# Attention on Trainium2: each long TensorE piece of a slot cut in two, one part beside each score pair

## The chip, the cores and the metric

The kernel runs on one core of one Trainium2 chip. The time is that of one execution on the device, in microseconds (us), from the first to the last instruction with what the runtime adds around them. The chip's engines run independently and meet in semaphores: TensorE (PE: matmuls; PEld: its weight loads), VectorE (DVE), ScalarE (ACT), GpSimd (POOL), and SyncE (SP), which here only starts DMA transfers.

## The reference, cut to what matters

The network has two layers on x of 4 batches x 512 tokens x 256 features, float32. It runs ffn, attention, ffn with the weights of layer 0, then the same with those of layer 1; a layer norm stands ahead of each block, whose result is added to x. The attention (16 heads of 16 features):

```python
q, k, v = proj(Wq, bq), proj(Wk, bk), proj(Wv, bv)      # layer 1: W plus a rank-16 update
scores = einsum('bhqd,bhkd->bhqk', q, k) / sqrt(16)
# layer 0 only: scores += slope[h] * position of key; causal mask
attn = softmax(scores, axis=-1)
ctx = einsum('bhqk,bhkd->bhqd', attn, v)
return ctx @ Wo + bo
```

The feed-forward blocks (a mixture of 8 experts and a shared expert) are not touched.

## The kernel before, in words

One attention phase (`attention_phase`) is one program for each engine, written out in one fixed order. It works through 4 batches `b`; a batch is 4 groups `g` of 4 heads, numbered through as `m = 4b + g`; a group is 8 **slots**, so a batch is 32 slots `t`. A slot handles one block `k` of 128 keys for two of the group's heads (`u = t % 8`, `k = u // 2`).

In each slot TensorE makes two **score pairs**. A pair is one matmul of `max_scores` (queries as rows, for the row maxima of the group that comes next, 4 slots ahead, `LAG`) and one of `scores` (keys as rows, with the maxima already folded in); one uses rows 0 to 63 of the array and the other rows 64 to 127. VectorE takes the maxima (`take_max`), ScalarE the exponentials (`exps`), which write `probs`. `max_scores` and all other results for VectorE go around a ring of 3 PSUM banks (`banks`; `use(unit)` waits until unit - 3 has been taken), `scores` around another 3 (`ps_scores`). In layer 0 (causal) short matmuls `scores_masked` follow, and rows that are masked anyway are left out (pieces of 512, 384, 256, 128 columns for k = 0 to 3).

Beside the pairs TensorE has **long pieces**:
- `attend(m, k)` (L1290): the sum over a block of keys, 4 heads side by side in 32 columns of the array each, plain float32, in odd slots t for slots t-3 and t-2. All k of a group add up in the one bank `ps_o`. ScalarE copies that bank to `heads` (`keep_heads(m - 1)`, behind the exponentials of slot 2 of group m), and `attend(m, 0)` in slot 3 waits for that copy (`heads_kept`).
- `spread_den` (L1315): the denominators, in slot 3 of each group; ScalarE inverts them (`invert_den`), GpSimd multiplies (`make_context`).
- `output` (L1323) for the batch before, in slots 7 and 9; `project` and `project_v` (L68 to L70) for the next batch, in slots 8, 10, 16, 18 and 24, 26. A `project` is split by ScalarE (`split_hi`) and VectorE (`split_lo`) and copied by DMA (`stack_rows`) into the rows from which the scores are made.
- `turn_max` (L1299) in slot 4: it transposes the maxima of the next group. ScalarE (`keep_max`), VectorE (`split_max`, L1535, in slot 5) and four transfers of SP (`stack_max`, L1147) bring them into `q_stack`, and the first `scores` of the next group waits for them (`max_stacked`).

VectorE also does the layer norm of a later batch: `stats` at slot 7 and `normalise` at slot 9 (L95, L124); `ln.turn` transposes it on TensorE at slots 13 and 15.

## Time and profile before

| | |
|---|---|
| time, median of 3 runs | 1722.87 us (1718.9 to 1726.45) |
| the profiled execution: its own time, its span | 1719.89 us, 1718.1 us |
| busy: PE, PEld, DVE, ACT, POOL | 1427.3, 1030.9, 1011.0, 766.4, 353.6 us |
| mean granted TensorE clock (1 is 2.4 GHz, 0.5 is 1.2 GHz) | 0.906 |
| slots of layer 0's attention | from 296.7 to about 582 us |
| slots of layer 1's attention | from 1146.7 to about 1439 us |

A row of the timeline is: start in the span, duration, engine, line, operation, out<-in, shape, how many instructions are merged in it, and in brackets how long the engine sat idle before it and who ended that. Matmuls overlap and their ends are modelled: how long a piece holds TensorE is read from its start to the start of the next piece, not from its duration. Plain float32 matmuls leave two records each. A row of busy time in a stretch is: from and to, length, then busy us (and instructions) of PE, PEld, DVE, ACT, POOL, the granted clock, the DMA engines' busy share, GB/s.

### The profile page before, as it was taken

The page shows a single profiled execution, that of the slowest core. Times are in us where ns is not written, and L with a number is a line of the kernel's source. Part 1 is how long each engine was busy: PE and PEld are TensorE (multiplying, and loading weights), DVE is VectorE, ACT ScalarE, POOL GpSimd, SP SyncE. Part 2 cuts the span into 40 slices and gives each one's busy share as a digit, 9 for nine tenths or more (in the row PEclk, how much of TensorE's full clock was granted, in tenths as well). Part 3 has the DMA queues.
Part 4 walks back from the last instruction along what each step waited for, and adds up shares of the span by engine and source line. Part 5 has one row for each costly group of instructions (what it writes and reads, how often), then busy time and mean ns, then how long its engine had stood idle before and what let it go on. Part 6 is the DMA issues. An engine that isn't in the chain of part 4 may idle for free. (4 is left out here: it accounts for less than half of the span.)

```text
span 1718.1 us, 27379 instructions
## 1 busy us (share of the span) xinstructions
PE 1427.3 (83%) x8396; PEld 1030.9 (60%) x8396; DVE 1011.0 (59%) x2620; ACT 766.4 (45%) x1439; POOL 353.6 (21%) x328
## 2 busy tenths in 40 slices
PE   4689956999999866998688998779899888789897
PEld 2479944444444455997566988533434333678896
DVE  5765545656554176655676645477667652775454
ACT  3444432545454443544443544226565664444442
POOL 0411342210110023133221132220110100221133
PEclk9899986889998888999799999769999997899999
DMA  5425426505220133452331452355132201332443
GB/s 179 142 90 158 148 88 113 75 7 75 37 41 2 55 115 108 142 175 83 118 131 56 136 176 89 78 60 75 27 50 39 38 2 47 122 98 83 151 148 117
DMA packets 107417, 157.75 MB, mean 92 GB/s; under 512 B 17232, under 2 KB 77920, under 8 KB 107280
## 3 DMA queue, kind: packets, MB, share of 16 engines
q1 hardware_dynamic: 93008, 121.90, 28.2%
q0 software_dynamic: 14272, 34.10, 6.2%
q8 instruction: 77, 1.26, 0.3%
q14 instruction: 60, 0.49, 0.1%
HBM read 75.59 MB, written 54.53 MB: 76 GB/s over the span
## 5 line engine op out<-in xcount | busy, mean ns | idle before, releaser
L1446 ACT ACTIVATE a_probs<-pair_b 128x512 f32<-128x512 f32 (+3 forms) x512 | 234.3, 514 | 170.2 <-PE pair_b L1276 98.8
L398 POOL DMA_INDIRECT sorted_x<-rows,f_idx x128 | 131.9, 1030 | 453.3 <-DVE f_idx L778 419.2
L1269 PE MATMUL pair_b<-a_q_stack,a_k_stack 64*128 64x512 f32 (+3 forms) x512 | 191.6, 450 | 22.7 <-DMA a_q_stack<-a_max_lo 12.7
L410 POOL DMA_INDIRECT f_arena<-sorted_y,f_y_idx x128 | 123.0, 961 | 299.3 <-issue 174.1
L1256 PE MATMUL pair_a<-a_k_stack,a_q_stack 62*128 62x512 f32 (+3 forms) x334 | 148.1, 475 | 17.7 <-DVEq L1518 12.1
L68 PE MATMUL pair_a<-f_ws_hi,f_hid_hi 128*128 128x256 f32 x288 | 93.0, 323 | 65.4 <-DVE x L845 24.8
L1199 POOL TENSOR_TENSOR a_context<-a_heads,a_rden 128x512 f32<-128x512 f32 x32 | 40.8, 1276 | 501.3 <-ACT a_rden L1460 501.3
L68 PE MATMUL pair_b<-f_wr_hi,f_xt_hi 128*128 x384 | 135.8, 354 | 0.0
L1290 PE MATMUL bank<-a_probs,a_v_one 128*32 128x512 f32 (+3 forms) x1024 | 127.9, 575 | 5.3 <-ACT a_heads L1453 5.3
L641 ACT ACTIVATE f_hid_hi<-f_hid 128x512 fp32r<-128x512 f32 x72 | 45.5, 631 | 186.5 <-DVE f_hid L827 186.5
L70 PE MATMUL pair_b<-f_wr_hi,f_xt_lo 128*128 x384 | 127.4, 332 | 0.0
L69 PE MATMUL pair_b<-f_wr_lo,f_xt_hi 128*128 x384 | 127.1, 331 | 0.0
L1531 DVE TENSOR_REDUCE a_neg_max<-pair_a 128x1 f32<-128x512 f32 x170 | 110.1, 678 | 27.5 <-PE pair_a L1256 26.3
L68 PE MATMUL pair_b<-x_hi,f_ws_hi 128*128 128x512 f32 x288 | 121.7, 423 | 2.0 <-DVE f_ws_lo L865 2.0
L1269 PEld LDWEIGHTS pair_b<-a_q_stack,a_k_stack 64*128 64x128 f32 x512 | 84.1, 196 | 64.9 <-ACT a_probs L1446 40.5
L1256 PEld LDWEIGHTS pair_a<-a_k_stack,a_q_stack 62*128 62x128 f32 x334 | 63.9, 202 | 94.7 <-issue 37.0
L68 PE MATMUL pair_a<-f_wr_hi,f_hid_hi 88*128 x384 | 116.6, 304 | 4.3 <-ACT f_hid L693 4.3
L69 PE MATMUL pair_b<-x_lo,f_ws_hi 128*128 128x512 f32 x288 | 116.9, 406 | 0.0
L70 PE MATMUL pair_b<-x_hi,f_ws_lo 128*128 128x512 f32 x288 | 115.7, 402 | 0.0
L70 PE MATMUL pair_a<-f_wr_hi,f_hid_lo 88*128 x384 | 108.2, 282 | 0.0
L69 PE MATMUL pair_a<-f_wr_lo,f_hid_hi 88*128 x384 | 107.9, 281 | 0.0
L922 DVE TENSOR_TENSOR f_xt_lo<-misc,f_xt_hi 128x512 fp32r<-128x512 f32 x96 | 66.2, 689 | 66.1 <-ACT f_xt_hi L675 65.6
(248 smaller groups left out, 3452.4 us busy)
## 6 DMA issues: line engine op xcount, KB each, us to landing
f_arena<-sorted_x SPq DMA_DIRECT2D x192, 128.0 KB, 2.1
sorted_y<-f_hid SPq DMA_DIRECT2D x96, 256.0 KB, 2.1
f_arena<-in_routed SPq DMA_DIRECT2D x32, 608.0 KB, 3.9
sorted_x<-zero SPq DMA_DIRECT2D x64, 128.0 KB, 1.7
a_q_stack<-a_qk_hi SPq DMA_DIRECT2D x64, 128.0 KB, 4.2
a_k_stack<-a_qk_hi SPq DMA_DIRECT2D x64, 128.0 KB, 4.6
f_arena<-in_shared SPq DMA_DIRECT2D x18, 384.0 KB, 3.9
a_q_stack<-a_qk_lo SPq DMA_DIRECT2D x32, 128.0 KB, 5.1
```

The costliest lines, as they stand in the source:

```text
L68: pe.matmul(out, w_hi, x_hi, start=start, stop=False, skip_group_check=skip)
L69: pe.matmul(out, w_hi, x_lo, start=False, stop=False, skip_group_check=skip)
L70: return pe.matmul(out, w_lo, x_hi, start=False, stop=stop, skip_group_check=skip)
L398: pool.indirect_dma_start(out=sh.sorted_x[k // HB], out_offset=bass.IndirectOffsetOnAxis(ap=idx[:, s, k:k + 1], axis=0), in_=sh.rows[:, c ...
L410: pool.indirect_dma_start(out=got[:, k % GOT, s], out_offset=None, in_=sh.sorted_y[h], in_offset=bass.IndirectOffsetOnAxis(ap=y_idx[:, s, ...
L641: act.activation(hid_hi[:, k % 2], hid[:, k % 2], ACT.Copy).then_inc(hid_hi_made, 1)
L922: dve.tensor_tensor(xt_lo[:, i % 2], sh.misc[:], xt_hi[:, i % 2].bitcast(F32), ALU.subtract).then_inc(xlo_made, 1)
L1256: pe.matmul(out[:, 0:end], stack[0][rows, b % 2, 2 * g + pair, q * P:(q + 1) * P], stack[1][rows, b % 2, 2 * g + pair, 0:end], start=True, ...
L1269: ins = pe.matmul(ps_scores[n % RING][:, lo:S], stack[1][rows, b % 2, 2 * g + pair, k * P:(k + 1) * P], stack[0][rows, b % 2, 2 * g + pair ...
L1290: ins = pe.matmul(ps_o[32 * j:32 * (j + 1), lo:S], v_one[:, b % 2, k, HG * g + j], probs[:, (2 * k + j % 2) % PROBS, j // 2, lo:S], start= ...
L1446: act.activation(probs[:, u % PROBS, half, lo:S], ps_scores[n % RING][:, lo:S], ACT.Exp, scale=float(HD) ** -0.5).then_inc(b_taken, 1)
L1531: dve.tensor_reduce(out, got, AX.X, ALU.max, negate=True).then_inc(a_taken, 1)
```

## The change

Each long piece is made in two parts. Part 0 stands ahead of the first score pair of its slot, part 1 between the two pairs. `attend` and `spread_den` are cut by columns (halves), `project` by its two blocks of features, `project_v` by token tiles. `output` becomes four pieces of one tile each, in slots 6, 8, 10, 12, each with two groups of heads per part, and goes to a bank of 256 columns; the projections move to slots 14, 16, 18, 20. So odd slots have `attend` and even ones have the others. The denominators' two halves stand ahead of and behind the second pair of slot 3. ScalarE and VectorE take their work in the new order; `stack_rows` stands one group later in SP's queue. The layer norm keeps slots 7 and 9. Nothing is computed differently.

```diff
-PROJECT_SLOTS = (8, 10, 16, 18)
+OUT_SLOTS = (6, 8, 10, 12)
+PROJECT_SLOTS = (14, 16, 18, 20)
 V_SLOTS = (24, 26)
-OUT_SLOTS = (7, 9)
+STAT_SLOT, ROWS_SLOT = 7, 9
 LN_SLOTS = (13, 15)
...
-                def attend(m, k):
+                def attend(m, k, part):
 
                     b, g = m // G, m % G
-                    pe.wait_ge(b_taken, score_unit(m, 2 * k + 1, 0) + 1)
-                    if k == 0:
-                        if g == 0:
-                            pe.wait_ge(a_taken, v_unit(b) + 1)
-                        if m > 0:
-                            pe.wait_ge(heads_kept, m)
-                    lo = q_start(k)
+                    if part == 0:
+                        pe.wait_ge(b_taken, score_unit(m, 2 * k + 1, 0) + 1)
+                        if k == 0:
+                            if g == 0:
+                                pe.wait_ge(a_taken, v_unit(b) + 1)
+                            if m > 0:
+                                pe.wait_ge(heads_kept, m)
+                    width = (S - q_start(k)) // 2
+                    lo = q_start(k) + part * width
                     for j in range(HG):
-                        ins = pe.matmul(ps_o[32 * j:32 * (j + 1), lo:S], v_one[:, b % 2, k, HG * g + j],
-                                        probs[:, (2 * k + j % 2) % PROBS, j // 2, lo:S], start=(k == 0),
-                                        stop=(k == TT - 1), tile_position=(0, 32 * j), skip_group_check=True)
-                    ins.then_inc(pv_made, 1)
+                        ins = pe.matmul(ps_o[32 * j:32 * (j + 1), lo:lo + width], v_one[:, b % 2, k, HG * g + j],
+                                        probs[:, (2 * k + j % 2) % PROBS, j // 2, lo:lo + width],
+                                        start=(k == 0 and part == 0), stop=(k == TT - 1), tile_position=(0, 32 * j),
+                                        skip_group_check=True)
+                    if part == 1:
+                        ins.then_inc(pv_made, 1)
...
+                def beside(b, t, part):
+
+                    if t % 2:
+                        n = TT * G * b + (t - 3) // 2
+                        if n >= 0:
+                            attend(n // TT, n % TT, part)
+                    elif b > 0 and t in OUT_SLOTS:
+                        output(other_unit(b, t), b - 1, OUT_SLOTS.index(t), part)
+                    elif b < B - 1 and t in PROJECT_SLOTS:
+                        project(other_unit(b, t), b + 1, PROJECT_SLOTS.index(t), part)
+                    elif b < B - 1 and t in V_SLOTS:
+                        project_v(other_unit(b, t), b + 1, V_SLOTS.index(t), part)
...
-                        if others_at(b, t):
-                            if t in OUT_SLOTS:
-                                output(unit, b - 1, OUT_SLOTS.index(t))
-                            elif t in PROJECT_SLOTS:
-                                project(unit, b + 1, PROJECT_SLOTS.index(t))
-                            else:
-                                project_v(unit, b + 1, V_SLOTS.index(t))
-                            unit += 1
+                        dens = t % 8 == 3 and m > 0
+                        beside(b, t, 0)
+
+                        m2, n = G * b + (t + LAG) // 8 + 1, (t + LAG) % 8
                         if t < last_slot(b):
-
-                            m2, n = G * b + (t + LAG) // 8 + 1, (t + LAG) % 8
                             max_rows(m2, n)
                             max_scores(unit, m2, n, 0)
-                            scores(m, u, 1)
-                            scores(m, u, 0)
-                            max_scores(unit + 1, m2, n, 1)
-                        else:
-                            scores(m, u, 1)
-                            scores(m, u, 0)
+                        scores(m, u, 1)
                         if causal:
                             scores_masked(m, u, 1)
+                        beside(b, t, 1)
+                        if dens:
+                            misc_free(m + 1, m - 1, norms_before(b, t))
+                            spread_den(m - 1, 0)
+                        scores(m, u, 0)
+                        if t < last_slot(b):
+                            max_scores(unit + 1 + others_at(b, t), m2, n, 1)
+                        if causal:
                             scores_masked(m, u, 0)
-                        if t % 2 and TT * G * b + (t - 3) // 2 >= 0:
-                            n = TT * G * b + (t - 3) // 2
-                            attend(n // TT, n % TT)
-                        if t % 8 == 3 and m > 0:
-                            misc_free(m + 1, m - 1, norms_before(b, t))
-                            spread_den(m - 1)
+                        if dens:
+                            spread_den(m - 1, 1)
...
+                        exps(m, t % 8, 1)
                         if b < B - 1 and t in PROJECT_SLOTS:
-                            split_hi(unit_at(b, t), b + 1, PROJECT_SLOTS.index(t))
-                        exps(m, t % 8)
+                            split_hi(other_unit(b, t), b + 1, PROJECT_SLOTS.index(t))
+                        exps(m, t % 8, 0)
                         if t % 8 == 2 and m > 0:
                             keep_heads(m - 1)
                         if t % 8 == 3 and m > 0:
                             invert_den(m - 1)
...
+                        if b < B - 1 and t == STAT_SLOT:
+                            ln.stats(dve, (b + 2) % B, b + 2)
+                        if b < B - 1 and t == ROWS_SLOT:
+                            ln.normalise(dve, (b + 2) % B, b + 2)
+                        m2, n = G * b + (t + LAG) // 8 + 1, (t + LAG) % 8
+                        if t < last_slot(b):
+                            take_max(unit, m2, n, 0)
                         if t % 8 == LAG + 1 and t <= last_slot(b) + 1:
                             split_max(m + 1)
-                        if b < B - 1 and t == OUT_SLOTS[0]:
-                            ln.stats(dve, (b + 2) % B, b + 2)
-                        if b < B - 1 and t == OUT_SLOTS[1]:
-                            ln.normalise(dve, (b + 2) % B, b + 2)
-                        if others_at(b, t):
-                            if t in OUT_SLOTS:
-                                add_output(unit, b - 1, OUT_SLOTS.index(t))
-                            elif t in PROJECT_SLOTS:
-                                split_lo(unit, b + 1, PROJECT_SLOTS.index(t))
-                            else:
-                                keep_v(unit, b + 1, V_SLOTS.index(t))
-                            unit += 1
+                        if b > 0 and t in OUT_SLOTS:
+                            add_output(other_unit(b, t), b - 1, OUT_SLOTS.index(t))
+                        elif b < B - 1 and t in PROJECT_SLOTS:
+                            split_lo(other_unit(b, t), b + 1, PROJECT_SLOTS.index(t))
+                        elif b < B - 1 and t in V_SLOTS:
+                            keep_v(other_unit(b, t), b + 1, V_SLOTS.index(t))
                         if t < last_slot(b):
-                            take_max(unit, G * b + (t + LAG) // 8 + 1, (t + LAG) % 8)
+                            take_max(unit + 1 + others_at(b, t), m2, n, 1)
```

How the order moves on TensorE in slots 18 and 19 of layer 1's last batch, in which no output or projection stands. `a_neg_max` and the stacks are named above; L1256 is `max_scores`, L1269 `scores`, L1290 `attend`, L1315 `spread_den`. Before:

```order
L1256 MATMUL pair_a<-a_k_stack,a_q_stack 128x512
L1269 MATMUL pair_b<-a_q_stack,a_k_stack 128x512 x2
L1256 MATMUL pair_b<-a_k_stack,a_q_stack 128x512
L1256 MATMUL pair_a<-a_k_stack,a_q_stack 128x512
L1269 MATMUL pair_b<-a_q_stack,a_k_stack 128x512 x2
L1256 MATMUL pair_a<-a_k_stack,a_q_stack 128x512
L1290 MATMUL bank<-a_probs,a_v_one 32x512 x4
L1315 MATMUL misc<-a_heads,a_den_sel 128x512
```

After (the lines are now L1262, L1275, L1298 and L1326); the first `max_scores` of the piece belongs to slot 17:

```order
L1262 MATMUL pair_a<-a_k_stack,a_q_stack 128x512 x2
L1275 MATMUL pair_b<-a_q_stack,a_k_stack 128x512 x2
L1262 MATMUL pair_b<-a_k_stack,a_q_stack 128x512
L1298 MATMUL bank<-a_probs,a_v_one 32x256 x4
L1262 MATMUL pair_a<-a_k_stack,a_q_stack 128x512
L1275 MATMUL pair_b<-a_q_stack,a_k_stack 128x512
L1298 MATMUL bank<-a_probs,a_v_one 32x256 x4
L1326 MATMUL misc<-a_heads,a_den_sel 128x256
L1275 MATMUL pair_b<-a_q_stack,a_k_stack 128x512
L1262 MATMUL pair_a<-a_k_stack,a_q_stack 128x512
L1326 MATMUL misc<-a_heads,a_den_sel 128x256
```

`attend` of slot 19, which waits for `heads_kept`, stood behind both pairs of its slot, and its first half now follows slot 18's second pair directly. The denominators (misc<-a_heads) are cut around the second pair.

VectorE in slots 7 and 8 of a batch of layer 1 (L1531, now L1553: `take_max`; L1555, now L1577: `add_output`; L95, now L96: `stats`). Before:

```order
L95 BN_STATS ln_st<-x 128x6 x4
L98 BN_AGGR ln_mv<-ln_st 128x2 x4
L1555 TENSOR_TENSOR x<-pair_a,x 128x512
L1531 TENSOR_REDUCE a_neg_max<-pair_b 128x1
L1531 TENSOR_REDUCE a_neg_max<-pair_a 128x1
```

After, from slot 7 on, with `normalise` (L115 to L125) in slot 9:

```order
L96 BN_STATS ln_st<-x 128x6 x4
L99 BN_AGGR ln_mv<-ln_st 128x2 x4
L1553 TENSOR_REDUCE a_neg_max<-pair_b 128x1
L1553 TENSOR_REDUCE a_neg_max<-pair_a 128x1 x2
L1577 TENSOR_TENSOR x<-pair_b,x 128x256
L1553 TENSOR_REDUCE a_neg_max<-pair_a 128x1
L115 TENSOR_TENSOR ln_u<-ln_r 128x4
L117 SCALAR_TENSOR_TENSOR ln_u<-ln_mv,ln_u 128x4
L120 TENSOR_SCALAR ln_u<-ln_u 128x4
L122 TENSOR_TENSOR ln_r<-ln_u,ln_r 128x4
L125 TENSOR_SCALAR rows<-x,ln_mv,ln_r 128x256 x4
L1553 TENSOR_REDUCE a_neg_max<-pair_a 128x1
```

The layer norm's long work stays where it was, but the `output` that stood on TensorE beside it is spread over four slots.

## Rows read from the trace of the kernel before

**Rows 1.** Busy time in stretches: a full batch of layer 0, one of layer 1

```profile
364.08:438.36 74.28, 68.81 (x432) 34.96 (x433) 41.29 (x158) 36.86 (x88) 7.41 (x5) 0.93 0.32 44
1214.77:1290.99 76.22, 68.58 (x369) 30.95 (x369) 52.54 (x95) 45.76 (x88) 7.45 (x5) 1.00 0.29 43
```

**Rows 2.** TensorE timeline, last group of a batch of layer 1, into the next

```profile
1284.75 0.60 PE L1299 MATMUL misc<-identity,a_neg_max 128*4 128x128 f32 x4
1285.27 0.50 PE L1256 MATMUL pair_b<-a_k_stack,a_q_stack 62*128 62x512 f32 x1
...
1290.99 0.50 PE L1269 MATMUL pair_b<-a_q_stack,a_k_stack 64*128 64x512 f32 x2
...
1294.00 0.39 PE L1269 MATMUL pair_b<-a_q_stack,a_k_stack 64*128 64x512 f32 x1
...
1296.01 1.07 PE L1290 MATMUL bank<-a_probs,a_v_one 128*32 128x512 f32 x8 [0.57 <-ACT a_heads L1453]
1297.00 1.13 PE L1315 MATMUL misc<-a_heads,a_den_sel 128*128 128x512 f32 x2
1298.06 0.50 PE L1256 MATMUL pair_a<-a_k_stack,a_q_stack 62*128 62x512 f32 x1
...
1298.86 0.60 PE L1299 MATMUL misc<-identity,a_neg_max 128*4 128x128 f32 x4
```

**Rows 3.** ScalarE timeline there: exponentials of slot 2, the copy to heads

```profile
1294.29 1.09 ACT L1446 ACTIVATE a_probs<-pair_b 128x512 f32<-128x512 f32 x2 [0.64 <-PE pair_b L1269]
1295.26 0.60 ACT L1453 ACTIVATE a_heads<-bank 128x512 f32<-128x512 f32 x1
```

**Rows 4.** TensorE timeline, slots 7 to 9 of a batch of layer 1

```profile
1226.61 3.72 PE L1323 MATMUL pair_a<-a_wo,a_context 128*128 128x256 f32 x16
1230.26 0.50 PE L1256 MATMUL pair_b<-a_k_stack,a_q_stack 62*128 62x512 f32 x1
...
1230.93 1.06 PE L1290 MATMUL bank<-a_probs,a_v_one 128*32 128x512 f32 x8
1231.92 0.50 PE L68 MATMUL pair_a<-x_hi,a_wqk_hi 128*128 128x512 f32 x1
...
1233.51 0.50 PE L1256 MATMUL pair_b<-a_k_stack,a_q_stack 62*128 62x512 f32 x1
...
1235.20 3.72 PE L1323 MATMUL pair_a<-a_wo,a_context 128*128 128x256 f32 x16 [0.95 <-DVEq L1518]
```

**Rows 5.** VectorE timeline there: a maximum, the layer norm

```profile
1227.08 0.67 DVE L1531 TENSOR_REDUCE a_neg_max<-pair_a 128x1 f32<-128x512 f32 x1
1227.68 1.38 DVE L95 BATCH_NORM_STATS2 ln_st<-x 128x6 f32<-128x256 f32 x4
1229.09 0.38 DVE L98 BATCH_NORM_AGGREGATE ln_mv<-ln_st 128x2 f32<-128x6 f32 x4
...
1236.44 0.15 DVE L114 TENSOR_TENSOR ln_u<-ln_r 128x4 f32<-128x4 f32 x1
...
1237.22 1.38 DVE L124 TENSOR_SCALAR rows<-x,ln_mv,ln_r 128x256 f32<-128x256 f32 x4
```

**Rows 6.** TensorE timeline of layer 0: two masks, a short sum, then a projection

```profile
390.61 0.28 PE L1276 MATMUL pair_b<-a_mask 128*128 128x128 bf16 x2
390.83 0.42 PE L1290 MATMUL bank<-a_probs,a_v_one 128*32 128x128 f32 x8
391.18 0.50 PE L68 MATMUL pair_a<-x_hi,a_wqk_hi 128*128 128x512 f32 x1
```

**Rows 7.** TensorE timeline of layer 0, at the change of batches

```profile
438.36 0.50 PE L1269 MATMUL pair_b<-a_q_stack,a_k_stack 64*128 64x512 f32 x2 [0.77 <-DMA a_q_stack<-a_max_lo]
...
444.60 1.87 PE L1290 MATMUL bank<-a_probs,a_v_one 128*32 128x512 f32 x8
```

**Rows 8.** Busy time and granted clock of a stretch there

```profile
440.00:444.00 4.00, 4.00 (x22) 1.76 (x22) 2.36 (x9) 2.45 (x6) 0.00 (x0) 0.50 0.00 0
```

**Rows 9.** The page's DMA issues: count, KB each, median us to landing

```profile
a_q_stack<-a_qk_lo SPq DMA_DIRECT2D x32, 128.0 KB, 5.1
```

More of the change, by code:

```diff
@@ L1308, in misc_free, with spread_den @@
                     pe.wait_ge(ln.lo, KT * ln.done + norms)
-                def spread_den(m):
-                    pe.wait_ge(heads_kept, m + 1)
-                    if m == 0:
-                        pe.wait_ge(o_loaded, 48)
-                    pe.matmul(misc[:], den_sel[:], heads[:], start=True, stop=True).then_inc(den_made, 1)
-                def output(unit, b, half):
-                    out = use(unit)
-                    for g in range(G):
-                        pe.wait_ge(context_made, G * b + g + 1)
-                        for q in range(2):
-                            rows = slice((2 * half + q) * P, (2 * half + q + 1) * P)
-                            ins = pe.matmul(out[:, q * D:(q + 1) * D], context[:, g, rows], wo[:, g],
-                                            start=(g == 0 and q == 0), stop=(g == G - 1), skip_group_check=True)
-                    ins.then_inc(a_full, 1)
+                def spread_den(m, part):
+                    if part == 0:
+                        pe.wait_ge(heads_kept, m + 1)
+                        if m == 0:
+                            pe.wait_ge(o_loaded, 48)
+                    c = slice(part * S // 2, (part + 1) * S // 2)
+                    ins = pe.matmul(misc[:, c], den_sel[:], heads[:, c], start=True, stop=True)
+                    if part == 1:
+                        ins.then_inc(den_made, 1)
@@ new lines, in output @@
+                def output(unit, b, q, part):
+                    if part == 0:
+                        use(unit)
+                    for g in range(2 * part, 2 * part + 2):
+                        pe.wait_ge(context_made, G * b + g + 1)
+                        ins = pe.matmul(banks[unit % RING][:, 0:D], context[:, g, q * P:(q + 1) * P], wo[:, g],
+                                        start=(g == 0), stop=(g == G - 1))
+                    if part == 1:
+                        ins.then_inc(a_full, 1)
@@ L1343, in _ @@
                 for n in range(2 * KT):
-                    project(unit, 0, n)
+                    for part in range(2):
+                        project(unit, 0, n, part)
                     unit += 1
@@ L1347, in _ @@
                 for half in range(2):
-                    project_v(unit, 0, half)
+                    for part in range(2):
+                        project_v(unit, 0, half, part)
                     unit += 1
@@ L1402, in _ @@
                             ln.turn(pe, misc, b + 2, LN_SLOTS.index(t))
-                attend(G * B - 1, TT - 1)
+                for part in range(2):
+                    attend(G * B - 1, TT - 1, part)
                 misc_free(G * B, G * B - 1, KT * (B + 1))
-                spread_den(G * B - 1)
-                for half in range(2):
-                    output(out_unit(B - 1, half), B - 1, half)
+                for part in range(2):
+                    spread_den(G * B - 1, part)
+                for q in range(TT):
+                    for part in range(2):
+                        output(out_unit(B - 1, q), B - 1, q, part)
             @block.scalar
@@ L1601, in _ @@
                                 ln.split_lo(dve, misc, b + 2, LN_SLOTS.index(t - 1))
[L1602 to L1603 removed]
+                for q in range(TT):
+                    add_output(out_unit(B - 1, q), B - 1, q)
 def program(nc, dram, out, phases):
```

98 lines of the change are left out of this document (49 added, 49 removed).

## The prediction, made before the changed kernel ran

> **What bounds the kernel now.** I read the page first. TensorE is busy over most of the span, and the change touches only the two attention phases, about 285 and 293 us of it (the table of times). Next I read the busy time in one full batch of each. Both last 74 to 76 us, with VectorE busy 41 and 53 us, ScalarE 37 and 46 us [rows 1]. No engine but TensorE is near full, and TensorE's 69 us overstate it, because ends are modelled. So I read the timeline by starts, which gives what each piece really holds: a score pair 0.335 us (two in 0.67), a sum of 512 columns 0.99 us, `spread_den` 1.06, `output` 3.65, `project` 1.59 [rows 2, 4], `turn_max` 0.52 [rows 2].
>
> A full batch of layer 1 is then 64 pairs (21.4), 16 sums (16.0), 4 denominators (4.2), 4 `turn_max` (2.1), 2 outputs (7.3), 4 projections (6.4), 2 `project_v` and 2 layer-norm transposes (I take 1.6 and 0.6 each: 4.4). That is 61.8 us of work in 76.2, so 14.4 us of waits. In layer 0 a slot's two pairs and two masks hold about 0.83 us (the masks 0.22 of it [rows 6]); a sum holds 0.35 us at 128 columns [rows 6] and 0.99 at 512, so about 0.14 + 0.21 per 128 columns. The batch is again 61.8 us of work (26.6 for 32 slots, 10.8 for 16 sums, the rest as above) in 74.3, so 12.5 us of waits and slow clock.
>
> Two loops set these waits. One is a chain. From `turn_max` of one group to the first scores of the next pass 6.24 us (1284.75 to 1290.99), over ScalarE, VectorE and four transfers [rows 2]; from there to the next `turn_max` 7.87 us. The other is the ring of three banks: after a `project`, TensorE stands 0.95 us until VectorE's reads free one [rows 4].
>
> **The change, part by part.** All sums are per full batch.
>
> *More starts, +5.4 us (1 to 5.5).* A sum of no columns would still hold 0.14 us by the line above, so 16 sums in halves add 2.2. `project` holds 1.59 us for 6 matmuls that stand 0.23 apart inside it, so it has 0.2 of its own; I take 0.2 for each full-array piece: 4 for denominators, 4 + 2 for projections, 6 for outputs (8 parts instead of 2), 3.2 in all. Score pairs hold 0.335 us even one behind the other, so they pay for a change of piece already. In layer 0 the masks no longer stand together: 0 to 0.1 us a slot, I take 1.6. The low end is the case in which a part's start hides in the loads of weights.
>
> *The copy to `heads`, +5.2 us (2.4 to 7.6).* `attend(m, 0)` waits for it. Before, both pairs of slot 3 stood ahead of it and TensorE still sat 0.57 us [rows 2]. From slot 2's last scores (1294.00) to the sum (1296.01) are 2.01 us: 0.29 to the first exponential, two of them until 1295.26, the copy 0.60, 0.15 to the start [rows 2, 3]. The exponentials and the copy don't move. In the new order TensorE comes to the wait 0.335 us behind slot 2's last pair, so it sits 2.01 - 0.34 = 1.67 us where slot 2 has no piece (group 0), and 0.49 less, 1.2, where a piece between the pairs has let one exponential run earlier (groups 1 to 3). Mean 1.3, four times. Behind the waiting instruction stand both score pairs, so ScalarE and VectorE get nothing either. Bounds: 0.6 as now, 1.9 with ScalarE late as well.
>
> *The layer norm on VectorE, +2.0 us (0 to 3.4).* `stats` takes 1.38 us and its aggregation 0.38, `normalise` 0.78 for four short steps and 1.38 [rows 5]. They were covered by 3.65 us of `output`. Now a piece of 1.8 to 2.2 us stands on TensorE's odd slot (two halves of a sum and two pairs: 1.8), and the next even slot's piece needs the bank of that slot's first maximum: 0.3 + 0.6 + 1.8 + 0.6 = 3.3 us after slot 6's last pair, where TensorE comes after 2.15. That is a wait of 1.1, and 1.5 for `normalise`: 2.6 if nothing else waits there, I take 2.0. VectorE's maxima queue behind it.
>
> *Waits that go, -11.4 us in layer 1 (-8 to -13), -9.4 in layer 0 (-6 to -10.5).* Long pieces no longer empty the engines behind them, and VectorE reads a maximum ahead of `split_max`. Of layer 1's 14.4 us I keep 2.0 for the chain and 1.0 for `split_lo`. The chain does not shorten: in group 3, with nothing in slots 4 to 7, TensorE would reach the next group 5.0 us behind `turn_max`, and the scores come no earlier than 6.24. Of layer 0's 12.5 I keep 0.5 for the chain and 2.5 for `split_lo`.
>
> *At nothing.* The projections that come later: `max_scores` of slot 20 needs the copies of slot 16's `project`. The last of its six transfers is issued about 1.5 us (two splits) and 5 x 0.6 behind it and needs some 5 us more, by the median of 5.1 to landing [rows 9]: about 9 us at most, while TensorE makes its second pair, two sums, a projection, a denominator, the pairs of three slots and the wait above, 8.6 us. If that cover is short, 1 to 3 us a batch are lost. `make_context` waits for slot 12 instead of 9; its next reader is in slot 18. Smaller `add_output` saves VectorE time where it isn't short.
>
> **Sum.** Layer 1: 5.4 + 5.2 + 2.0 - 11.4 = +1.2 a batch. Layer 0: 5.4 + 1.6 + 5.2 + 2.0 - 9.4 = +4.8. Each phase has two full batches; the first has no outputs, the last no projections, layer norm or late maxima, and I count these two as one: 3 x 1.2 + 3 x 4.8 = +18 us. On the profiled execution's 1719.9 us that is **1738 us**; the median of the runs shown is 3 us above that execution, inside their spread. The bounds: with the low ends, layer 1 gives 1 + 2.4 - 13 = -9.6 and layer 0 -7.1 a batch, which is -50 in all; I don't think all low ends come together, and go to about a third of it, 1704. With the high ends (5.5 + 7.6 + 3.4 - 8 = +8.5, and 5.5 + 3.2 + 7.6 + 3.4 - 6 = +13.7) it is +67, 1787; I go to 1768.
>
> **Rivals.**
> - *The interleaving pays* (0.25). The mechanism is the one of the waits that go, with the copy to `heads` costing no more than now: if pieces in slot 2 and ScalarE running ahead bring the wait down to 0.6 us, and VectorE's layer norm finds the ring full, a batch gains 5.4 + 2.4 - 11.4 = -3.6 in layer 1 and -2 in layer 0, -17 us: 1703. It decides at a wait for the copy of about 0.55 us: with the layer norm free, layer 1 breaks even at 1.5. For it speaks ScalarE's 46 of 76 us; against it that the 2.01 us are a chain of latencies and not a queue.
> - *The clock falls* (0.12). In layer 0, TensorE sat 0.77 us for the maxima and had short pieces around it, and in the next stretch the granted clock was 0.50, with a sum taking 1.87 us instead of 1.07 [rows 7, 8, 2]; some 7 us at 1.2 GHz, which cost about 2.5. The new waits are longer and come in each of 31 groups. If 18 of them bring it about: +45, 1783. Against it: layer 1 was granted 1.00 throughout the batch with 0.57 and 0.95 us of idling [rows 1, 2, 4]. The Trainium skill (TensorE: Matmul & The Clock Gate, "A second HAM failure mode: psum-queue depth-cycling") says that short idling between groups of matmuls, as banks are cycled, can make the clock swing between its two levels. By that rule, this rival holds; layer 1's rows speak against it, layer 0's for it.
> - *The chain sets the group anyway* (0.13). If ScalarE's and VectorE's rows stay where they are against `turn_max`, groups stay at 14.1 us and the parts fill waits: 1720 to 1726.
> - *Starts cost nothing* (part of the first rival, 0.05 of it). A stream holds TensorE for its columns alone, and the 0.14 and 0.2 us are waits that merely look like starts: -32 us on the sum, 1706. The same page of the Trainium skill ("Step-by-step: what each phase is for") says this: a matmul's drain overlaps the next one's fill, so the gap is its columns only. Rows of 128 and 512 columns on one line speak against it here [rows 2, 6].
>
> **How the numbers follow.** My forecast (slower, by 5 to 50 us) has 0.50, the clock 0.12, no change 0.13, the gain 0.25. What this measurement tells from no change is about 0.5%, 9 us. Slower by more: 0.12 and most of 0.50, so 0.58; within: 0.17; faster: 0.25. The range of 1704 to 1768 leaves the ends of the first two rivals out.
>
> **What would show it.** Right: TensorE's sums waiting for the copy to `heads` some 30 times for over 1 us, against 0.57 us in the group read above; 1.1 us and more ahead of the pieces in slots 8 and 10; two halves of a sum holding 1.1 us or more. Wrong: a group without extras in layer 1 below 14.1 us from `turn_max` to `turn_max`, ScalarE's copy starting earlier against slot 2, a batch of layer 1 under 74 us, or a granted clock that changes in either direction.

## The result and the profile after

The changed kernel takes **1856.53 us** (median of 4 runs, 1849.63 to 1865.72), the kernel before 1724.66 beside it: a ratio of 1.077 (95% interval 1.072 to 1.081), 132 us slower. I had forecast 1738 (1704 to 1768): the direction was right, the size far too small. Executions that fell into the device's slower state are left out of every time and ratio, and no profile is read of e3 and e5, whose profiled executions were slow.

The profiled execution has a span of 1847.8 us, 129.7 more than before. From the first to the last copy to `heads`, layer 0's attention grew from 259.4 to 343.2 us and layer 1's from 267.7 to 310.5; the rest grew by 3 us. Busy time in the two full batches that answer to [rows 1], from the first scores of a batch to those of the next:

```profile
386.16:480.55 94.39, 85.05 (x568) 44.03 (x568) 43.83 (x161) 40.58 (x88) 7.40 (x5) 0.83 0.26 35
1311.36:1397.79 86.43, 73.97 (x505) 34.29 (x506) 54.76 (x97) 49.45 (x88) 7.46 (x5) 0.98 0.27 38
```

Layer 1 lost 10 us a batch, with a granted clock of 0.98 instead of 1.00; layer 0 lost 20 and its granted clock fell from 0.93 to 0.83. TensorE's timeline after the change of batches in layer 1, against [rows 2, 4]:

```profile
1407.92 0.49 PE L1275 MATMUL pair_b<-a_q_stack,a_k_stack 64*128 64x512 f32 x1
1408.35 0.64 PE L1298 MATMUL bank<-a_probs,a_v_one 128*32 128x256 f32 x8
1408.91 0.49 PE L1275 MATMUL pair_b<-a_q_stack,a_k_stack 64*128 64x512 f32 x1
...
1409.34 1.13 PE L1335 MATMUL pair_b<-a_wo,a_context 128*128 128x256 f32 x4
1410.40 0.50 PE L1262 MATMUL pair_a<-a_k_stack,a_q_stack 62*128 62x512 f32 x1
...
1415.51 1.13 PE L1335 MATMUL pair_a<-a_wo,a_context 128*128 128x256 f32 x4 [1.13 <-DVE a_neg_max L1553]
...
1422.07 2.05 PE L1335 MATMUL pair_a<-a_wo,a_context 128*128 128x256 f32 x4 [1.50 <-DVE a_neg_max L1553]
1424.05 0.79 PE L1262 MATMUL pair_b<-a_k_stack,a_q_stack 62*128 62x512 f32 x1
...
1427.96 0.64 PE L1298 MATMUL bank<-a_probs,a_v_one 128*32 128x256 f32 x8 [1.26 <-ACT a_heads L1475]
```

Half a sum holds 0.56 us (1408.35 to 1408.91), two parts of an output 1.06 each. A pair with another piece behind it holds 0.43 (1407.92 to 1408.35), where two pairs together held 0.67 [rows 4]. The layer norm's waits stand in slots 8 and 10, 1.13 and 1.50 us, and the copy's in slot 3, 1.26. The 2.05 us at 1422.07 are not all work at full clock: from 1422.00 to 1424.10 the granted clock is 0.53, and this part holds 1.98 us instead of 1.06. VectorE and ScalarE there, against [rows 3, 5]:

```profile
1420.04 1.38 DVE L125 TENSOR_SCALAR rows<-x,ln_mv,ln_r 128x256 f32<-128x256 f32 x4
1421.33 1.28 DVE L1553 TENSOR_REDUCE a_neg_max<-pair_a 128x1 f32<-128x512 f32 x2
```

```profile
1424.98 0.60 ACT L1468 ACTIVATE a_probs<-pair_b 128x512 f32<-128x512 f32 x1 [3.78 <-PE pair_b L1275]
...
1427.23 0.59 ACT L1475 ACTIVATE a_heads<-bank 128x512 f32<-128x512 f32 x1
```

The first of the two maxima behind the 1.38 us of `normalise` frees the bank at about 1422.0; both pairs of slot 10 stand behind the waiting piece, so ScalarE gets nothing for 3.78 us, some of it because of the half clock. Over the whole kernel (total, times, longest) the wait for the copy was 5.3 us in 13 before and is now:

```profile
PE bank L1298 <- ACT a_heads L1475: 38.3, 29, 2.0
```

### The profile page after: what moved, and what is told of

Read it like the earlier page. It is cut to its first block and busy times, and to the rows that moved or that the text cites. A ratio compares the mean times of both kernels' runs of the same rounds, so it can differ in the third digit from the quotient of the medians.

```text
span 1847.8 us, 29603 instructions
## 1 busy us (share of the span) xinstructions
PE 1532.4 (83%) x9484; PEld 1091.9 (59%) x9484; DVE 1029.2 (56%) x2636; ACT 794.5 (43%) x1439; POOL 355.8 (19%) x328
## 5 line engine op out<-in xcount | busy, mean ns | idle before, releaser
L1468 ACT ACTIVATE a_probs<-pair_b 128x512 f32<-128x512 f32 (+3 forms) x512 | 257.7, 516 | 336.2 <-PE pair_b L1282 199.0
L1275 PE MATMUL pair_b<-a_q_stack,a_k_stack 64*128 64x512 f32 (+3 forms) x512 | 245.5, 506 | 14.0 <-DMA a_q_stack<-a_max_lo 13.9
L1298 PE MATMUL bank<-a_probs,a_v_one 128*32 128x256 f32 (+3 forms) x2048 | 164.7, 399 | 41.6 <-ACT a_heads L1475 38.3
L1262 PE MATMUL pair_a<-a_k_stack,a_q_stack 62*128 62x512 f32 (+3 forms) x342 | 168.5, 509 | 3.9 <-DVE a_neg_max L1553 2.7
L1275 PEld LDWEIGHTS pair_b<-a_q_stack,a_k_stack 64*128 64x128 f32 x512 | 103.0, 210 | 102.5 <-issue 45.9
L1553 DVE TENSOR_REDUCE a_neg_max<-pair_a 128x1 f32<-128x512 f32 x171 | 114.5, 683 | 61.6 <-PE pair_a L1262 59.2
L1549 DVE CUSTOM_DVE_ANT_0 a_masked<-pair_a,a_ahead 128x512 bf16<-128x512 f32 (+3 forms) x171 | 82.7, 488 | 103.9 <-PE pair_a L1262 101.0
L1262 PEld LDWEIGHTS pair_a<-a_k_stack,a_q_stack 62*128 62x128 f32 x342 | 70.8, 212 | 62.0 <-issue 32.7
```

The lines of the kernel that those rows point to most:

```text
L1262: pe.matmul(out[:, 0:end], stack[0][rows, b % 2, 2 * g + pair, q * P:(q + 1) * P], stack[1][rows, b % 2, 2 * g + pair, 0:end], start=True, ...
L1275: ins = pe.matmul(ps_scores[n % RING][:, lo:S], stack[1][rows, b % 2, 2 * g + pair, k * P:(k + 1) * P], stack[0][rows, b % 2, 2 * g + pair ...
L1298: ins = pe.matmul(ps_o[32 * j:32 * (j + 1), lo:lo + width], v_one[:, b % 2, k, HG * g + j], probs[:, (2 * k + j % 2) % PROBS, j // 2, lo:l ...
L1468: act.activation(probs[:, u % PROBS, half, lo:S], ps_scores[n % RING][:, lo:S], ACT.Exp, scale=float(HD) ** -0.5).then_inc(b_taken, 1)
L1549: dve.tensor_tensor_reduce(out=masked[:, unit % RING, 0:end], in0=got, in1=ahead[:, S - end:S], scale=-1.0, scalar=-NEG, op0=ALU.add, op1= ...
L1553: dve.tensor_reduce(out, got, AX.X, ALU.max, negate=True).then_inc(a_taken, 1)
```

## The experiments

A batch below is from the copy to `heads` in a batch's first group to the next batch's, in the profiled execution. "Half-clock time" is time in which TensorE was granted half its full clock. By layer it is counted in the one profiled execution in steps of 0.5 us, from 20 us ahead of the layer's first copy to its last. The last column is for the whole execution, 2 x (1 - mean granted clock) x span, and is the mean over all executions that the times are taken from; it scatters by some 10 to 20 us from one execution to the next, so one profile alone says little of a small difference.

| kernel | us, median | ratio to before, 95% | half clock, layer 0 / 1, profiled execution | half clock, whole execution, mean |
|---|---|---|---|---|
| before | 1721 to 1725 | 1 | 54 / 22 us | 338 us (315 to 370) |
| changed | 1856.5 | 1.077 (1.072 to 1.081) | 176 / 51 | 504 (485 to 533) |
| e1_sum_early | 1740.1 | 1.010 (1.006 to 1.013) | 56 / 20 | 344 |
| e2_slot3_back | 1784.1 | 1.038 (1.034 to 1.041) | 117 / 25 | 398 |
| e3_norm_spread | 1842.6 | 1.071 (1.067 to 1.076) | not read | 496 |
| e4_sum_whole | 1834, 1859 | none | 168 / 62 | 478 |
| e5_sums_back | 1770.1 | 1.025 (1.019 to 1.030) | not read | 388 |
| e6_quarters_alone | 1732.3 | 1.006 (1.003 to 1.009) | 76 / 18 | 354 |
| e7_sums_alone | 1714.1 | 0.994 (0.991 to 0.996) | 58 / 18 | 315 |
| e8_masks_together | 1785.3 | 1.033 (1.028 to 1.039) | 141 / 12 | 392 |
| e9_others_between | 1761.3 | 1.022 (1.018 to 1.025) | 90 / 22 | 371 |
| e10_dens_together | 1842.4 | 1.070 (1.067 to 1.074) | 136 / 40 | 472 |
| e11_copy_early | 1819.0 | 1.057 (1.053 to 1.060) | 150 / 40 | 463 |
| e12_sums_copy_early | 1712.4 | 0.994 (0.992 to 0.997) | 54 / 6 | 320 |
| e13_filler | 1843.5 | 1.069 (1.065 to 1.073) | 134 / 63 | 470 |
| e14_sums_copy_max | 1709.9 | 0.992 (0.989 to 0.995) | 54 / 5 | 314 |
| e15_mended | 1758.0 | 1.024 (1.018 to 1.030) | 100 / 28 | 383 |

### The wait for the copy to heads

```diff
 # e1: the kernel before
+                        if t % 8 == 3 and m > 0:
+                            attend(m, 0)
                         if t < last_slot(b):
...
-                        if t % 2 and TT * G * b + (t - 3) // 2 >= 0:
+                        if t % 2 and TT * G * b + (t - 3) // 2 >= 0 and (t % 8 != 3 or m == 0):
```

> The kernel before, with one edit: the sum over the first block of keys (slot 3 of each group) stands ahead of its slot's two score pairs, whole. Theory 1 (the wait for the copy to heads is a wait and nothing more): each of 31 groups waits about 1.2 to 1.7 us instead of the 0.57 before, +20 to +35 us in all, shared evenly by the two attention phases, granted clock of the first about as before (0.93). Theory 2 (the wait also lets the clock fall in layer 0): layer 0's phase alone gains 40 us or more and its granted clock is under 0.85, layer 1's about +15. Rival (ScalarE's queue absorbs it): within 9 us of before.

```profile
PE bank L1290 <- ACT a_heads L1455: 47.2, 30, 1.8
```

The wait became longer than in the changed kernel, 42 us more than before, and cost 16 us. The half-clock time stayed: 56 and 20 us by layer, and 344 us in the whole execution against 332 in the executions of before beside it, which is inside the scatter. So it is theory 1, at less than its price: some of what is waited for here is not waited for later. In the batch 1242.95 to 1320.81 of layer 1 the wait is 5.5 us longer than in its counterpart before and the batch only 1.6. Theory 2 falls: 15 waits of over 1 us in layer 0 did not lengthen its half-clock time in this order.

```diff
 # e2: the changed kernel, slot 3 in the order of before
+                        if t % 8 == 3:
+                            for part in range(2):
+                                attend(m, 0, part)
...
 # e10: the changed kernel, only the denominators' halves together
+                            for part in range(2):
+                                spread_den(m - 1, part)
...
 # e11: the changed kernel, ScalarE
-                        exps(m, t % 8, 0)
                         if t % 8 == 2 and m > 0:
                             keep_heads(m - 1)
+                        exps(m, t % 8, 0)
```

> The changed kernel, with slot 3 of each group in the order of before (both pairs, then the sum, then the denominators, each still in two adjacent parts). Theory 1: the 38.3 us of waits for the copy shrink to about 5, so about -33 us, 1823. Theory 2: layer 0's granted clock comes back to 0.9 and the kernel gains 70 us or more, 1785 or less. Rival (the clock falls because of the short pieces, whatever waits): -33 us or less, and layer 0's granted clock stays at about 0.75.

> The changed kernel with the two halves of the denominators together behind slot 3's second pair; the halves of the sum stay where the change puts them, with their wait for the copy to heads. With all of slot 3 in the order of before it took 1784. Theory 1 (the wait for the copy makes slot 3's loss): 1840 to 1850, 5 to 15 us under the changed kernel. Theory 2 (the cut denominators around the pair, which need the same copy and the transposed maxima's bank, make it): 1800 or less.

> The changed kernel with one edit on ScalarE: the copy to heads stands between the two exponentials of slot 2 and not behind both. Theory 1 (the wait is a chain of latencies, and the copy is its last link): it starts 0.5 us earlier, the wait falls from 1.3 to about 0.8 in 31 groups, -15 us, and more, -30 to -50, if the waits are what keeps the clock low in layer 0. Rival (the second exponential is now what TensorE waits for): within 9 us of the changed kernel.

In the changed kernel the same wait is dear. Slot 3 in its old order is worth 72 us for 33 us of wait, the earlier copy 37 us for 25; the denominators' cut alone 14, and its interval overlaps the changed kernel's a little. Part is the clock (398, 463 and 472 us at half clock in the whole execution instead of 504), but a full batch of layer 1 fell from 86.4 us at 0.98 to 80.4 (e2) and 81.4 (e11) at 1.00 as well. The expectation of e2 had "1785 or less" for theory 2 and it came out at 1784, but its granted clock did not come back to 0.9 over layer 0 as a whole. Two successive full batches of layer 0 in e2, the same code and the same work:

```profile
379.22:459.58 80.36, 75.55 (x570) 41.38 (x568) 43.32 (x161) 39.86 (x90) 7.41 (x5) 0.95 0.30 41
459.58:549.59 90.01, 85.01 (x570) 45.24 (x568) 43.55 (x161) 40.28 (x89) 7.41 (x5) 0.82 0.27 37
```

This prices the clock: 2 x (1 - clock) x length is 8.0 us and 32.4 us at half clock, 24.4 more for a batch 9.65 longer, so **0.40 us for each us at half clock**. e13's two batches (83.03 us at 0.97, 91.95 at 0.85) give 0.39. All executions of all kernels, each compared with the others of its own kernel, give 0.35 (134 executions, by their spans and mean granted clocks). The changed kernel has 122 us more of it in layer 0 and 29 in layer 1 (166 in the whole execution): 53 to 60 us by these prices. In the same way about 40 of e2's 72 us are the clock, 15 of e11's 37 and 12 of e10's 14.

### The layer norm, and sums in one piece

```diff
 # e3: VectorE, behind the slot's maxima
+                            if t in (1, 3, 5, 7):
+                                ln.stats_of(dve, (b + 2) % B, b + 2, t // 2)
+                            if ROWS_SLOT <= t < ROWS_SLOT + TT:
+                                ln.row(dve, (b + 2) % B, b + 2, t - ROWS_SLOT)
...
 # e4: TensorE, ahead of both pairs
+                            attend(n // TT, n % TT, 0, True)
```

> The changed kernel, with the layer norm of VectorE cut up: the statistics of one token tile behind the maxima of slots 1, 3, 5, 7, and the normalised rows one tile each behind the maxima of slots 9 to 12. My term was +2.0 us for each of the batches that have it; the trace of the changed kernel has 1.13 + 1.50 us ahead of the pieces in slots 8 and 10. Theory 1: both waits go, 6 batches x 2.0 to 2.6: -12 to -16 us. Theory 2 (they too let the clock fall): -25 us or more. Rival (the wait moves to the next ring bank): within 5 us of the changed kernel.

> The changed kernel, with each attention sum in one piece again, ahead of its slot's two pairs, which stand together in odd slots. The wait for the copy stays. Theory 1 (starts and isolated pairs cost time): the sum's own 2.2 us a batch and 0.1 us for each of the 32 pairs that stand together again, about -4 us a batch in layer 1 and in layer 0, -30 us in all. Theory 2 (many short pieces keep the clock down in layer 0): layer 0's granted clock rises by 0.05 or more and layer 0 gains 25 us or more, layer 1 15. Rival (starts cost nothing, as VectorE or ScalarE are behind anyway): within 9 us of the changed kernel.

e3 gained 10 us by its ratio and 14 by its median; my term was 6 x 2.0. The two intervals overlap, so this gain is not shown beyond the scatter. e4 is inconclusive: its two times, 1834 and 1859, lie on both sides of the changed kernel's, and the 30 us of its theory 1 are neither shown nor excluded. A whole sum ahead of both pairs, behind the same wait, saves its start and delays both pairs; that these cancel is a guess.

### Which pieces carry the loss

```diff
 # e5: sums and denominators as before, the others stay cut
+                            attend(n // TT, n % TT, 0, True)
...
 # e6: the kernel before, outputs in quarters, whole
-PROJECT_SLOTS = (8, 10, 16, 18)
+PROJECT_SLOTS = (14, 16, 18, 20)
-OUT_SLOTS = (7, 9)
+OUT_SLOTS = (6, 8, 10, 12)
...
 # e7: the kernel before, sums of slots 1, 5, 7 in halves
+                        sum_part(b, t, 0)
...
+                        sum_part(b, t, 1)
                         scores(m, u, 0)
...
 # e9: e5 with both parts in one place
-                        beside(b, t, 0)
...
+                        beside(b, t, 0)
                         beside(b, t, 1)
```

> The changed kernel, with attention sums and denominators whole again and behind both pairs as before; outputs and projections stay in two parts, in their new slots. Theory 1 (the split sums, the pairs that they leave alone and slot 3 carry most of the loss): near before, +12 us for the layer norm's waits and some +8 for the other pieces' starts, 1735 to 1745, granted clock of layer 0 again 0.91. Theory 2 (outputs and projections between the pairs are as harmful): 1770 or more. Rival (what the interleaving was to gain is real for these): 1715 or less.

> The kernel before, with only the slots changed: outputs as four whole pieces of one tile in slots 6, 8, 10, 12, projections whole in 14, 16, 18, 20, all ahead of their slot's pairs as before; sums untouched. Theory 1 (moving costs only the layer norm's cover, +2.0 us in 6 batches, and gives back some waits behind 3.65 us outputs): 1720 to 1735. Rival (the later projections are late for the scores that need them, or waits are saved): over 1740, or under 1710.

> The kernel before, with only the attention sums of slots 1, 5 and 7 of each group in halves, one ahead of the first pair and one between the pairs; slot 3, outputs, projections and all their slots as before. Theory 1 (each half costs a start of 0.14 us and each pair that stands alone 0.1 us): 12 x 0.14 + 24 x 0.1 = +4.1 us a batch, 8 batches, 1750 to 1755. Theory 2 (short pieces alone also let layer 0's clock fall): clock of layer 0 under 0.85 and 1770 or more. Rival (they fill waits and cost nothing): within 9 us of before.

> The changed kernel with sums and denominators as before, and each output and projection as one unbroken piece between its slot's two pairs. With both parts apart (one ahead of the first pair) this kernel took 1773 us; whole and ahead of both pairs 1732. Theory 1 (the cut is what costs: a part holds its bank of the ring open over a pair and waits for it one bank earlier, and the halves cost starts): 1735 to 1745, layer 0's granted clock back at about 0.9. Theory 2 (the place between the pairs costs, since the second pair's results come 1.6 to 2 us behind the first's): 1765 to 1780.

e5 came out at the bound of its theory 2, e6 as its theory 1. The cut sums of slots 1, 5 and 7 are no loss in the old order: alone they **gain** 9 us (e7, the rival's side), though each costs a start (12 a batch x 0.14). But e7 also has 26 us less at half clock than the executions of before beside it (315 against 341), and by the prices above that is all of the gain: that they fill waits is not shown. In the new order the same cut costs: e2, which has it, is 14 us slower than e5, which doesn't and differs otherwise only in the halves of slot 3. The new slots cost 9 us (e6), of which about 5 are the clock (354 us at half clock against 341). The place between the pairs costs 29 more (e9); this step also parts the masks of layer 0 and takes over the new order of ScalarE and VectorE, so the 29 are not the place alone. The cut of outputs and projections costs 5 to 9 more (e5), within the scatter. So e9 lies between its two theories, and the place with what comes with it is the larger part. Layer 1's batch, e6 and then e9:

```profile
1242.85:1317.74 74.89, 68.39 (x370) 31.37 (x368) 52.51 (x97) 45.98 (x90) 7.43 (x5) 1.00 0.31 44
```

```profile
1262.03:1340.03 78.00, 68.93 (x370) 31.69 (x368) 53.60 (x97) 46.35 (x89) 7.45 (x5) 1.00 0.31 42
```

Two rows of e9's timeline in that batch:

```profile
1274.14 1.99 PE L1332 MATMUL pair_b<-a_wo,a_context 128*128 128x256 f32 x8 [1.05 <-DVE a_neg_max L1545]
1280.06 1.99 PE L1332 MATMUL pair_a<-a_wo,a_context 128*128 128x256 f32 x8 [1.42 <-DVE a_neg_max L1545]
```

Of the 3.1 us, 2.5 are these two waits of outputs for VectorE's maxima, which e6 does not have. The ring fits them: behind the first maximum of its slot, an output takes bank U + 1 and needs unit U - 2 taken, the first maximum of the slot before, where in e6 it takes U and needs U - 3. With `stats` or `normalise` on VectorE, that one unit is the wait. In layer 0 the batch went from 75.2 to 80.5 us with a wait of 1.3 of this kind; a mask between the two pairs came with it there, and I didn't separate that in this kernel. In the changed order I did:

```diff
 # e8: e2, with both masks behind the second pair
-                            scores_masked(m, u, 1)
                         beside(b, t, 1)
...
                         if causal:
+                            scores_masked(m, u, 1)
                             scores_masked(m, u, 0)
```

> The changed kernel with slot 3 in the order of before (1784 us), and in layer 0 the two masks of a slot together again behind its second pair. In the changed kernel a mask held 0.28 us apart and 0.18 together. Theory 1 (a mask apart costs a start): 0.1 us x 64 a batch less, -20 to -25 us, 1760. Theory 2 (the masks' later start keeps ScalarE waiting by as much): 1780 to 1790. If short pieces are what lets the clock fall, layer 0's clock rises by 0.04 or more and the gain is 35 us or more.

No gain clear of the scatter: theory 2. The profiled execution had more half-clock time in layer 0 than e2's (141 against 117 us), but over all executions e8 had no more than e2 (392 against 398), so the clock did not hide a gain.

### The clock in layer 0, and what adds up

```diff
 # e13: the changed kernel, slot 3 of layer 0, ahead of the sum
+                            for _ in range(10):
+                                pe.matmul(ps_scores[n3 % RING][:, 0:P], mask[:, 0], mask[:, 1], start=True, stop=True)
...
 # e12: e7, with keep_heads(between) between the exponentials of slot 2
+                        if half == 0 and between is not None:
+                            keep_heads(between)
...
 # e14: e12, with split_max between slot 5's maxima
+                        if half == 0 and between is not None:
+                            between(arg)
```

> The changed kernel, with 10 short matmuls added in layer 0 ahead of slot 3's first half of the sum in each group, where TensorE sits 1.2 us for the copy to heads. They multiply the mask's constants into columns of the score bank that nothing reads, so the output is the same; at full clock they hold about 0.6 us. Theory 1 (half clock in layer 0 goes on for long because TensorE is idle in slot 3): the 176 us at half clock shrink to 130 or less, and the kernel is 15 us or more faster although it does more. Theory 2 (it goes on because of the short pieces around the pairs, or needs longer work than this): half clock stays at 150 us or more, and the time is the same or up to 15 us longer.

> The changed kernel with three of its costs taken out together: slot 3 in the order of before (alone 1784 us), the layer norm spread (alone -10), the copy to heads between slot 2's exponentials (alone -37). Theory 1 (what remains is the place of outputs and projections around the first pair, and the first two overlap little with the third): 1765 to 1775. Theory 2 (with the waits gone the clock recovers as well and the order pays): 1735 or less. Rival (the copy's 37 us and slot 3's 72 are the same wait, so only the norm's 10 come on top): 1770 to 1780.

> The kernel before with the sums of slots 1, 5 and 7 in halves (1714 us), and the copy to heads between the two exponentials of slot 2. Theory 1 (slot 3's sum waits 0.5 to 0.9 us for the copy in the groups that have little else): the wait goes, -5 to -12 us, 1705. Rival (the group is then set by the chain of the maxima, whose scores wait for the later exponential): within 5 us of 1714.

> The kernel before with the sums of slots 1, 5, 7 in halves and the copy to heads between slot 2's exponentials (1712 us), and in slot 5 VectorE takes the first maximum ahead of split_max. Theory 1 (TensorE waits there for the bank of that maximum, 0.2 to 0.5 us): up to 31 x 0.4, -5 to -12 us. Rival (the chain of the maxima, of which split_max is a link, sets the plain groups and comes 0.6 us later): 0 to +10 us.

e13 fell between its theories, close to the first: 13 us faster with more work (the intervals touch), half-clock time in layer 0 134 instead of 176 us. In the whole execution it is 34 us less, which by the prices above is nearly the whole gain. So with less idling in slot 3 the clock stayed down for less, though e10, which leaves the wait for the copy at 38.9 us, has as little half-clock time (472 us against 470). And in this stretch of e13, TensorE was busy 35.91 of 36.00 us, nothing waited, and the clock was 0.50 throughout:

```profile
562.00:598.00 36.00, 35.91 (x176) 17.66 (x170) 11.37 (x43) 11.08 (x24) 1.27 (x1) 0.50 0.01 2
```

The last wait, 0.47 us for the stacked maxima, ended at 560.15, just ahead of the stretch. So idle time is not needed to hold the clock down. The stretch is full of short pieces:

```profile
576.57 0.58 PE L1275 MATMUL pair_b<-a_q_stack,a_k_stack 64*128 64x256 f32 x1
577.08 0.29 PE L1282 MATMUL pair_b<-a_mask 128*128 128x128 bf16 x1
577.30 0.86 PE L1298 MATMUL bank<-a_probs,a_v_one 128*32 128x192 f32 x8
```

In the changed kernel layer 0's clock falls as often as before, 9 times; what differs is how long it stays down: 3 to 10 us a fall before, up to 48 now. The number of falls doesn't go with the time (e8 has 16 of them and e15 5). e15 mends slot 3, the norm and the copy together. In its full batches little of the loss is left:

```profile
380.33:458.70 78.37, 75.72 (x570) 41.41 (x568) 44.29 (x161) 40.19 (x89) 7.42 (x5) 0.94 0.31 42
1260.00:1337.21 77.21, 71.46 (x506) 35.05 (x504) 54.62 (x97) 48.53 (x89) 7.44 (x5) 1.00 0.30 43
```

It gained 98 us where the three parts alone gained 119, which is between its theories 1 and 2, and is still 35 us above before, in the batches at either end and at half clock (100 us of it in layer 0, not 54). e12 is not to be told from e7, as its rival had it. e14, the kernel before with three small edits, is faster than both kernels, 1709.9 us; its own step over e12, 2.5 us, is less than either theory's and can't be told from none.

## Why the prediction was wrong

The signs that I had named for being right all came: 29 waits of the sums for the copy of over 1 us, 1.13 and 1.50 us in slots 8 and 10, two halves of a sum holding 1.12 us. So did one sign of being wrong, a granted clock that changes. The sum was 114 us short, and most of that lies in other terms than these signs.

Point by point for layer 1's batch (1219.05 to 1295.26 before, 1315.57 to 1402.01 after: +10.2 us, forecast +1.2), read by starts:

- *More starts, +5.4.* Right: +4.8 (sums 2.1, denominators 0.4, outputs 1.1, projections 0.8, `project_v` 0.4).
- *"Score pairs hold 0.335 us even one behind the other, so they pay for a change of piece already."* Wrong. A pair ahead of another kind of piece holds 0.43; 53 such pairs a batch instead of 22 are +2.8 us. I had read 0.335 only where two pairs stood together; the kernel before has such pairs too, 22 a batch.
- *The copy to `heads`, +5.2.* Right by the trace: 5.7 in four waits. Its price was not the same as its length: 16 us for 42 of it in the kernel before (e1), 37 for 25 us of it in the new order (e11, some 15 of them by the clock).
- *The layer norm, +2.0.* Right: 1.13 + 1.50 in the trace; 10 to 14 us in all (e3, within the scatter) against my 12.
- **Waits that go, -11.4 and -9.4: the first failed step.** In layer 1 all other waits together fell by 5.7 us (10.2 - 4.8 - 2.8 - 5.7 - 2.6), half of the 11.4; some 1.4 us of half clock in this batch (3.4 us of it) stand against them. About 2 of the 14.4 us that I called waits were pairs ahead of other pieces (22 x 0.09). And new waits behind VectorE came: 1.26 ahead of a projection, whose bank comes one unit sooner in the ring than before, and 0.73 and 0.36 ahead of the layer norm's transposes, which need VectorE's splits. The waits that the trace shows as such did not fall at all in the batch: 6.1 us before, 12.2 after, the copy and the layer norm among them. The misses of these five terms (-0.6, 2.8, 0.5, 0.6, 5.7) are the 9.0 us that the batch is over the forecast.
- *Layer 0, +4.8.* At the clock of before a batch would take about 86 us (91.64 at 0.87, 95.46 at 0.82, so 0.8 us for each 0.01, taken to 0.94), 12 more than 74. In the batch of 91.64 us the waits that the trace shows are 9.7 us, where a batch before had 5.0: the copy 4.6, the layer norm 2.2, a projection 1.2. It looks like the same fault, but I did not take this batch apart by starts.
- **The clock, at nothing in the sum: the second failed step, and the larger one.** It was a rival with 0.12. It did fall, and 53 to 60 of the 127 us in the two phases are its (by the prices above), about half of the 114 that the forecast was short. The rival's price was right (2.5 us for 7 at half clock is 0.36 for each), and its +45 was near by luck: it had 18 more falls of 7 us in mind, and layer 0 has as many falls as before, but longer ones. Its mechanism, that the new waits bring the clock down, is not enough: in the old order they didn't (e1), and 36 us at half clock passed without any (e13). Whether they have a share in the new order is open: e2, e11 and e13, which take waits for the copy away, all have less half-clock time, but so has e10, which leaves them.
- *The rival that the interleaving pays* has a slip in its sum: for layer 0 it leaves out the 1.6 us for the masks, so it should be 0 and not -2, and 1709 and not 1703. *The chain sets the group anyway* did not come true either: from `turn_max` to `turn_max` the plain group ahead of 1406.83 takes 15.6 us (from 1391.20), not 14.1.
- *At nothing*: projections and contexts that come later show no wait of their own for the stacks in layer 1's batch. That held.

Two rules of the Trainium skill were weighed in the prediction, both from "TensorE: Matmul & The Clock Gate". That short idling between groups of matmuls can swing the clock (the section "A second HAM failure mode: psum-queue depth-cycling") is not borne out by e1, whose waits left the clock alone, and does not explain e13's 36 us; e2, e11 and e13 as wholes go its way, e10 doesn't. That a drain overlaps the next fill, so that a matmul's gap is its columns (the Trainium skill, same page, "Step-by-step: what each phase is for"), does not cover what a cut costs here: half a sum holds 0.56 us, and half of a whole one's 0.99 is 0.50.

What is still open: what keeps the clock down for so long, since the same kernel has batches at 0.95 and 0.82; the short pieces are a suspect that no run here tests alone. Open too are what outputs and projections between the pairs cost in layer 0 beyond the ring's wait, and why the cut sums raise the mean clock in the old order (e7).

## What to carry to other kernels

A cut piece pays twice, for its own start and for the neighbours that it separates, so count changes of piece and not pieces. Before a wait is booked as a gain, subtract what is work in it, and ask which bank or copy the moved piece will need at its new place: one unit sooner in a ring of three brought two waits of 2.5 us together into a batch. Price a wait by what stands behind it: 42 us more of one wait cost 16 us in one order, and taking 25 away gave 37 in another. And where a kernel is not at full clock, compare the mean granted clock over all executions before a gain of some microseconds is put down to the order.

## What the runs showed of the hardware that was not expected

- TensorE can be granted half clock for 36 us while it is busy 35.91 of them and waits for nothing.
- Thirty waits of up to 1.8 us (e1) did not bring the clock down more often or for longer than before, beyond the scatter.
- A us at half clock cost 0.35 to 0.40 us here. It would be 0.50 if TensorE's time were all work at the pace of its clock; a part of it is waits for other engines (12.2 us in the batch of layer 1 above).
